# Narrower operands for three groups of small matmuls in a graph-network and expert kernel

## The chip, the cores and the metric

The kernel runs on one core of a Trainium2 chip. The metric is the device time of one execution in microseconds (us). Three executions of the kernel before took 3578.75, 3586.47 and 3586.81 us, median 3586.47. The engines are named PE (TensorE; PEld are its weight loads, LDWEIGHTS), DVE (VectorE), ACT (ScalarE), POOL (GpSimd) and SP (SyncE, which issues DMAs).

## The reference, cut to what matters

A graph layer over 12500 nodes of 256 features and 200000 edges, then a feed-forward layer with 8 experts:

```
x = x + gnn(layernorm(x), src, dst, edge_weight)
    # msgs = edge_weight * xn[dst]; agg = segment_sum(msgs, src)
    # h = relu(bn(((1+eps)*xn + agg) @ W1 + b1)); h = relu(bn(h @ W2 + b2))
x = x + ffn(layernorm(x))
    # H = gelu(x @ W1 + b1); probs = softmax(H @ Wg + bg); out = probs[top] * (H @ Wd[top] + bd[top])
```

The edges come sorted by `dst`. The change touches only the segment sum's preparation: which message goes to which bucket of 128 target nodes, and how it is sent there.

## The kernel before, in words

The program is a row of stages, each a block in which every engine runs its own list of instructions, ordered by semaphores and written out by hand; there is no scheduler.

**Sort** (function `sort_edges`, about 65 to 566 us of the trace). The edges lie in 112 groups of 14 x 128, in 4 batches of 28 (`BATCH`). For every group n, DVE's `buckets` writes a one-hot tile `hot` (L503). PE's `count(n)` (L639, 4 matmuls: three of 396 columns, one of 198) adds the group's bucket counts into row g = n mod 28 of a PSUM tile; its weights are a slice of `only`, 128 columns of which one is ones. Only rows 0 to 27 of the sum are ever read. DVE's `offsets` turns a batch's counts into start ranks (`offset`, rows 0 to 27, L531 and L532). PE's `rank(n)` then gives each edge its rank, in two halves h of the PSUM tile: for each half two matmuls of `offset` against `spread` (L660, which picks row g of `offset` and copies it to all 128 rows) and two of `hot` against `rank` (L664), accumulated in the same banks. DVE's `highest(n)` reduces each half (L538). A half is overwritten only after it has been reduced, so PE's first half of n+1 waits for DVE's first reduction of n, and the reduction waits for L664. In a batch PE's order is rank(n), then count(n+27); the last batch has no counts.

**Send** (`send_messages`, about 566 to 1404 us). For each of the 112 groups: `sort` (L883, 14 matmuls) finds for each output slot the edge that belongs in it, ACT copies the result, `turn_local` (L893, one matmul with 16 weight columns) turns it, ACT writes its 16 rows into `localT` (L963), `cast` (L902, two halves of 8 matmuls against `spread`) copies each of the 16 rows to all 128 rows, DVE compares them to a one-hot `pick` (L839), and `gather` (L915, 4 x 8 matmuls) picks the rows of a window that SP loads. ACT moves the result out of PSUM (L948) and POOL sends it with four indirect DMAs a group (L796). PE's list for a group is: cast half 0, gather 2 and 3 of the group before with `sort` between them, turn_local, cast half 1, gather 0 and 1.

The stages after (collect, two linear layers, gate, experts) are not touched. Lines of them that the prediction reads: L1808 and L1857 (matmuls with 128 contraction rows and 128 weight columns), L1817 and L1818 (16 weight columns), L1831 (16 contraction rows), L1844 (128 by 128), all in `gate`; and in the sort L647, L649, L650, a chain of small matmuls at the start of each batch. The trace writes a matmul's contraction rows and weight columns as 128\*128 ahead of the moving operand's shape.

Ahead of all this `offset` (L437, DVE) and `localT` (L785, POOL) are set to zero in full, as the matmuls read all 128 of their rows.

Of the kernel before, what the change touches and what calls it, by code (L numbers as in the profile page):

```python
# [7 lines left out]
F16 = mybir.dt.float16  # L8
BF16 = mybir.dt.bfloat16
I32 = mybir.dt.int32  # L10
ALU = mybir.AluOpType
ACT = mybir.ActivationFunctionType
AX = mybir.AxisListType

P = 128
# [19 lines left out]
GE = GT * P  # L35
# [130 lines left out]
class Edges:  # L166

    def __init__(self, m):

        self.of_bucket = m.sb("of_bucket", [P, NB, 2], BF16)
        self.of_row = m.sb("of_row", [P, P, 2], BF16)
        self.of_slot = m.sb("of_slot", [P, QJ, 2], BF16)
        self.of_run = m.sb("of_run", [P, RUNS], F16)
        self.run = m.sb("run", [P, QS])
        self.down = m.sb("down", [P, 1])
        self.ident16 = m.sb("ident16", [P, P], BF16)
        self.ones = m.sb("ones", [P, P])
        self.below = m.sb("below", [P, P])
        self.change = m.sb("change", [P, P])  # L180
        self.rank = m.sb("rank", [P, P], BF16)
        self.only = m.sb("only", [P, BATCH - 1 + P], BF16)
        self.spread = m.sb("spread", [P, BATCH, P], F16)
        self.far = m.sb("far", [P, 1])

        self.bucket = m.sb("bucket", [P, NG, GT], BF16)
        self.vals = m.sb("vals", [P, NG, T2, VALS, 2], BF16)
        self.row = m.sb("row", [P, NG, GT], BF16)
        self.slot = m.sb("slot", [P, NG * T2, VALS, 2], BF16)

        self.dest = m.sb("dest", [P, NG, QS], I32)
        self.run_node = m.sb("run_node", [P, NG, QS])

        self.first = m.sb("first", [NB, NG])
        self.bases = m.sb("bases", [1, NG], I32)
# [5 lines left out]
def sort_edges(nc, c, k, x, src, dst, weight, gnn_eps, table):  # L201

    with ExitStack() as ctx:
# [21 lines left out]
        of_row = m.sb("of_row", [P, P, 2], I32)  # L225
        of_run = m.sb("of_run", [P, RUNS], I32)
        run = m.sb("run", [P, QS], I32)
        only = m.sb("only", [P, BATCH - 1 + P], I32)
        equal = m.sb("equal", [P, P])
        tiles = m.sb("tiles", [BATCH, T2, NB, 2])  # L230
        pairs = m.sb("pairs", [BATCH, T2, NB])
        upto = m.sb("upto", [BATCH, T2 + 1, NB])
        offset = m.sb("offset", [P, T2, NB, 2], F16)
        need_i = m.sb("need_i", [BATCH, NB], I32)
        need = m.sb("need", [BATCH, NB])
        base = m.sb("base", [BATCH, NB])
# [23 lines left out]
        nsrc, ndst, nw, nbits, nf = (raw[0:NG, 2 * GE * n:2 * GE * (n + 1)].bitcast(dt)  # L260
                                     for n, dt in enumerate((I32, I32, F32, I32, F32)))
        flat = raw[0:NG, 10 * GE:16 * GE].rearrange("p (a e) -> p a e", a=1 + VALS)
        spread = raw[:, 16 * GE:16 * GE + 2 * BATCH * P].bitcast(I32).rearrange("p (a m) -> p a m", a=BATCH)

        x_in = [m.sem(f"x_in{s}") for s in range(2)]
        edge_in = m.sem("edge_in")
# [39 lines left out]
        with nc.Block() as block:  # L306
# [46 lines left out]
            @block.gpsimd  # L353
            def _(pool):
                pool.memset(nsrc[96:NG, :], NO_SOURCE).then_inc(pads_set, 1)
                pool.memset(nw[96:NG, :], 0.0).then_inc(pads_set, 1)
                pool.wait_ge(pads_set, 2)
                pool.iota(ramp[:], [[1, P]], base=0, channel_multiplier=-1).then_inc(iotas, 1)
                pool.iota(line[:], [[1, P]], base=0, channel_multiplier=0).then_inc(iotas, 1)
                pool.iota(down[:], [[0, 1]], base=0, channel_multiplier=1).then_inc(iotas, 1)  # L360
                pool.iota(rev[:], [[-1, NE]], base=NE, channel_multiplier=0).then_inc(iotas, 1)
                pool.iota(of_bucket[:], [[1, NB], [0, 2]], base=0, channel_multiplier=0).then_inc(iotas, 1)
                pool.iota(of_row[:], [[1, P], [0, 2]], base=0, channel_multiplier=0).then_inc(iotas, 1)
                pool.iota(of_run[:], [[1, RUNS]], base=0, channel_multiplier=0).then_inc(iotas, 1)
                pool.iota(run[:], [[P, QS]], base=0, channel_multiplier=1).then_inc(iotas, 1)
                pool.iota(only[:], [[1, BATCH - 1 + P]], base=1 - BATCH, channel_multiplier=0).then_inc(iotas, 1)
                pool.iota(spread, [[1, BATCH], [0, P]], base=0, channel_multiplier=-1).then_inc(iotas, 1)
                pool.wait_ge(iotas, 10)

                def rest(i, s):  # L370

                    pool.wait_ge(hi_ready, i + 1)
                    pool.tensor_tensor(both[:, s, :, D:2 * D], xn[:, s], both[:, s, :, 0:D].bitcast(F32),
                                       ALU.subtract).then_inc(lo_ready, 1)

                with pool.Fori(0, LAST // 2, 1) as i:
                    rest(2 * i, 0)
                    rest(2 * i + 1, 1)
                rest(LAST, 0)
# [44 lines left out]
            def _(dve):  # L424
# [9 lines left out]
                dve.memset(c.ones16[:], 1.0)  # L434
                dve.memset(k.ones[:], 1.0)
                dve.memset(upto[:, 0, :], 0.0)
                steps.link(dve.memset(offset[:], 0.0))  # L437
                dve.tensor_copy(k.of_bucket[:], of_bucket[:])
                dve.tensor_copy(k.of_row[:], of_row[:])
                dve.tensor_copy(k.of_slot[:], of_row[:, 0:QJ, :])  # L440
# [72 lines left out]
                def offsets(b):  # L513

                    steps.restart()
                    mine = slice(b * BATCH, (b + 1) * BATCH)
                    dve.wait_ge(counted, (b + 1) * BATCH)
                    steps.link(dve.tensor_copy(tiles[:].rearrange("g a b u -> g a (b u)"), counts[0:BATCH, 0:T2, 0:2 * NB]))
                    steps.link(dve.tensor_tensor(pairs[:], tiles[:, :, :, 0], tiles[:, :, :, 1], ALU.add))
                    for a in range(T2):  # L520
                        steps.link(dve.tensor_tensor(upto[:, a + 1, :], upto[:, a, :], pairs[:, a, :], ALU.add))
                    steps.link(dve.tensor_scalar(need_i[:], upto[:, T2, :], float(RUN - 1), None, ALU.add))
                    steps.link(dve.tensor_scalar(need_i[:], need_i[:], 2, None, ALU.arith_shift_right))
                    dve.tensor_copy(need[:], need_i[:]).then_inc(need_ready, 1)
                    dve.wait_ge(need_turned, b + 1)
                    dve.tensor_copy(runs[:, mine], ranks[0:NB, 0, 0:BATCH]).then_inc(runs_ready, 1)
                    dve.wait_ge(first_done, b + 1)
                    dve.tensor_copy(k.first[:, mine], ranks[0:NB, 4, 0:BATCH])
                    steps.link(dve.tensor_scalar(base[:], ranks[0:BATCH, 2, 0:NB], float(RUN), 1.0 - SCALE, ALU.mult, ALU.add))
                    steps.link(dve.tensor_tensor(pairs[:], upto[:, 0:T2, :], base[:].unsqueeze(1).to_broadcast([BATCH, T2, NB]), ALU.add))  # L530
                    dve.tensor_copy(offset[0:BATCH, :, :, 0], pairs[:])  # L531
                    dve.tensor_tensor(offset[0:BATCH, :, :, 1], pairs[:], tiles[:, :, :, 0], ALU.add).then_inc(offset_ready, 1)  # L532

                def highest(n):

# [82 lines left out]
            def _(pe):  # L618
# [14 lines left out]
                def count(n):  # L633

                    g = n % BATCH
                    pe.wait_ge(hot_ready, n + 1)
                    for a in range(0, T2, 2):
                        many, mine = pair_of(g, a)
                        ins = pe.matmul(counts[:, a:a + many, 0:2 * NB], k.only[:, BATCH - 1 - g:BATCH - 1 - g + P], mine,  # L639
                                        start=(g == 0), stop=(g == BATCH - 1))  # L640
                    ins.then_inc(counted, 1)

# [62 lines left out]
def send_messages(nc, c, k, table, messages):  # L705

    SLOTS = 4
    with ExitStack() as ctx:
# [3 lines left out]
        of_slot = m.sb("of_slot", [P, 2, T2 * VALS, QJ, 2], BF16)  # L712
        found = m.sb("found", [P, 2, VALS, QJ])
        local = m.sb("local", [P, 2, QJ], BF16)
        localT = m.sb("localT", [P, 2, P], F16)
        weight = m.sb("weight", [P, 2, QJ])
        pick = m.sb("pick", [P, QJ, P], F32R)
        window = m.sb("window", [P, SLOTS, 2 * D], F32R)
# [12 lines left out]
        found_ready = m.sem("found_ready")  # L731
        turned = m.sem("turned")
        localT_ready = m.sem("localT_ready")
        localT_clear = m.sem("localT_clear")
        cast_done = m.sem("cast_done")
        pick_ready = m.sem("pick_ready")
        window_in = [m.sem(f"window_in{s}") for s in range(SLOTS)]
# [27 lines left out]
        with nc.Block() as block:  # L765
# [16 lines left out]

            @block.gpsimd
            def _(pool):
                pool.memset(localT[:], 0.0).then_inc(localT_clear, 1)  # L785
                pool.memset(zeros[:], 0.0).then_inc(zero_set, 1)
                for s in range(SLOTS):
                    pool.memset(msg[:, s, :, :, ROW_W + 1:ROW], 0.0).then_inc(pads_set, 1)
# [85 lines left out]
            def _(pe):  # L874
# [20 lines left out]
                def cast(i, d, h):  # L895

                    if h == 0:
                        pe.wait_ge(localT_ready, i + 1)
                    if h == 1 or later(i, 1):
                        pe.wait_ge(pick_ready, 2 * i + h)  # L900
                    for b in range(QJ // 2):
                        ins = pe.matmul(ps_local[:, b, :], k.spread[:, h * (QJ // 2) + b, :], localT[:, d, :], start=True, stop=True)  # L902
                    ins.then_inc(cast_done, 1)

                def gather(i, s, turn, q):
# [35 lines left out]
            def _(act):  # L941
# [17 lines left out]
                def take_turned(i, d):  # L959
                    act.wait_ge(turned, i + 1)  # L960
                    if later(i, 2):
                        act.wait_ge(cast_done, 2 * (i - 1))
                    act.activation(localT[0:QJ, d, :], ps_turned[0:QJ, 0:P], ACT.Copy).then_inc(localT_ready, 1)  # L963

                def group(i, s, turn):
                    prev = (i - 1, (s - 1) % SLOTS, turn if s > 0 else turn - 1)
# [9 lines left out]
                    keep(i, s, turn, 1)  # L976

                take(0, 0)
                act.wait_ge(localT_clear, 1)
                take_turned(0, 0)  # L980
                all_groups(act, group)
                keep(NG - 1, SLOTS - 1, TURNS - 1, 2)
# [1213 lines left out]
```

## Time and profile before

| | us |
|---|---|
| median of three executions | 3586.47 |
| the profiled execution | 3586.81 |
| span of the trace | 3585.0 |
| PE busy | 2979.3 (83%) |
| PE weight loads | 2445.8 (68%) |
| DVE busy | 2553.1 (71%) |
| ACT busy | 1208.6 (34%) |
| POOL busy | 781.5 (22%) |
| L660 matmuls, 336 of 396 columns and 112 of 198 | 109.9 + 31.1 |
| L639 matmuls, the same numbers | 94.8 + 32.3 |
| L902 matmuls, 1792 | 145.8 |

Busy times are sums over the whole span; matmuls overlap in a pipeline and their ends are modelled, so the busy time of a group of matmuls is more than the time it holds the engine. The distance from the start of one matmul to the start of the next is read for that. What the table does not tell is who waits for whom in a stage; that is read from the waits and from stretches in order of time.

### The profile page before, as it was taken

The page shows a single profiled execution, that of the slowest core. Times are in us where ns is not written, and L with a number is a line of the kernel's source. Part 1 is how long each engine was busy: PE and PEld are TensorE (multiplying, and loading weights), DVE is VectorE, ACT ScalarE, POOL GpSimd, SP SyncE. Part 2 cuts the span into 40 slices and gives each one's busy share as a digit, 9 for nine tenths or more (in the row PEclk, how much of TensorE's full clock was granted, in tenths as well). Part 3 has the DMA queues.
Part 4 walks back from the last instruction along what each step waited for, and adds up shares of the span by engine and source line. Part 5 has one row for each costly group of instructions (what it writes and reads, how often), then busy time and mean ns, then how long its engine had stood idle before and what let it go on. Part 6 is the DMA issues. An engine that isn't in the chain of part 4 may idle for free. (4 is left out here: it accounts for less than half of the span.)

```text
span 3585.0 us, 67096 instructions
## 1 busy us (share of the span) xinstructions
PE 2979.3 (83%) x20000; PEld 2445.8 (68%) x20001; DVE 2553.1 (71%) x6181; ACT 1208.6 (34%) x2051; POOL 781.5 (22%) x731
## 2 busy tenths in 40 slices
PE   2666667888888886999999999896898889659998
PEld 1233336777777776888888888444676767559998
DVE  5999977777777775777777777335778787676665
ACT  2221103655656653000000000264454545353332
POOL 1211103555555553000000000000122222212222
PEclk9777887999999998999999999998999999879999
DMA  2323105878888887999999999001233334266664
GB/s 75 140 89 105 56 1 195 312 298 308 311 310 308 318 310 278 329 331 329 332 330 330 334 328 332 7 0 32 111 148 135 147 135 160 119 221 210 211 210 146
DMA packets 214716, 751.08 MB, mean 210 GB/s; under 512 B 28411, under 2 KB 64549, under 8 KB 189430
## 3 DMA queue, kind: packets, MB, share of 16 engines
q1 hardware_dynamic: 130694, 446.18, 36.8%
q0 software_dynamic: 83952, 304.02, 21.7%
q8 instruction: 37, 0.61, 0.1%
q14 instruction: 33, 0.27, 0.0%
HBM read 411.44 MB, written 353.16 MB: 213 GB/s over the span
## 5 line engine op out<-in xcount | busy, mean ns | idle before, releaser
L1214 PE MATMUL coll_ps_sum<-coll_rows,coll_hot 128*128 128x256 f32 x3724 | 823.9, 381 | 18.4 <-DVE coll_hot L1155 18.3
L1214 PEld LDWEIGHTS coll_ps_sum<-coll_rows,coll_hot 128*128 128x128 f32 x3724 | 702.3, 191 | 111.1 <-DVE coll_hot L1155 20.3
L1155 DVE TENSOR_SCALAR coll_hot<-coll_nodes,coll_rows 128x128 f32<-128x128 f32 x1862 | 494.7, 342 | 228.0 <-PE coll_ps_sum L1214 165.6
L915 PE MATMUL send_ps_msg<-send_window,send_pick 128*128 128x256 f32 x3584 | 537.7, 299 | 23.6 <-ACT send_msg L948 17.4
L948 ACT ACTIVATE send_msg<-send_ps_msg 128x1024 f32<-128x1024 f32 x448 | 456.4, 1026 | 279.2 <-PE send_ps_msg L915 196.9
L796 POOL DMA_INDIRECT messages<-send_msg,send_to x448 | 469.7, 1048 | 369.6 <-ACT send_msg L948 213.1
L915 PEld LDWEIGHTS send_ps_msg<-send_window,send_pick 128*128 128x128 f32 x3584 | 472.2, 199 | 29.8 <-ACT send_msg L948 19.1
L839 DVE TENSOR_SCALAR send_pick<-send_ps_local,edges_down 128x1024 fp32r<-128x1024 f32 x224 | 287.6, 1284 | 199.7 <-PE send_ps_local L902 143.4
L1247 ACT ACTIVATE nodes_hid<-coll_ps_turned 128x256 f32 (+1 forms) x98 | 37.5, 383 | 811.2 <-PE coll_ps_turned L1059 811.2
L2130 PE MATMUL exp_ps_y<-exp_w_hi,exp_hT_hi 128*128 x840 | 246.5, 293 | 1.0 <-DVE exp_hT_lo L2082 1.0
L2130 PE MATMUL exp_ps_y<-exp_w_hi,exp_hT_lo 128*128 x840 | 238.1, 283 | 0.0
L2130 PE MATMUL exp_ps_y<-exp_w_lo,exp_hT_hi 128*128 x840 | 237.9, 283 | 0.0
L1629 ACT ACTIVATE gate_act_h<-gate_ps_h,gate_b_sb 128x512 f32<-128x512 f32 x200 | 137.3, 686 | 290.1 <-PE gate_ps_h L1857 289.1
L1566 POOL IOTA gate_token_i<- 128x4 int32 x1 | 0.1, 131 | 1044.1 <-POOLq L1292 1044.1
L1575 POOL DMA_INDIRECT regions<-gate_pay,gate_where_i x100 | 109.9, 1099 | 522.0 <-DVEq L1740 499.2
L538 DVE TENSOR_REDUCE sort_place<-sort_banks 128x8 f32<-128x784 f32 x224 | 186.0, 866 | 20.5 <-PE sort_banks L664 18.5
L2026 ACT ACTIVATE exp_hT_hi<-exp_ps_t 128x1024 fp32r<-128x1024 f32 x105 | 107.7, 1026 | 263.7 <-PE exp_ps_t L2119 263.7
L660 PE MATMUL sort_banks<-sort_offset,edges_spread 128*128 128x396 f16 x448 | 121.5, 358 | 68.0 <-DVE sort_place L538 53.3
L1696 DVE TENSOR_TENSOR gate_act_lo<-gate_act_h,gate_act_hi 128x512 fp32r<-128x512 f32 x200 | 139.4, 697 | 51.0 <-ACT gate_act_hi L1630 50.4
L2002 POOL DMA_INDIRECT out_dram<-exp_res,exp_token x105 | 103.2, 983 | 332.5 <-DVE exp_res L2101 330.6
L2082 DVE TENSOR_TENSOR exp_hT_lo<-exp_ps_t,exp_hT_hi 128x1024 fp32r<-128x1024 f32 x105 | 128.6, 1225 | 60.1 <-ACT exp_hT_hi L2026 60.1
L1705 DVE COPY gate_pay<-gate_ps_b 128x512 f32<-128x512 f32 x200 | 138.0, 690 | 45.2 <-PE gate_ps_b L1808 35.0
(300 smaller groups left out, 5177.0 us busy)
## 6 DMA issues: line engine op xcount, KB each, us to landing
coll_rows<-messages SPq DMA_DIRECT2D x98, 1300.0 KB, 7.5
coll_rows<-messages SPq DMA_DIRECT2D x98, 1170.0 KB, 7.4
exp_pay<-regions SPq DMA_DIRECT2D x105, 646.0 KB
send_window<-node_table SPq DMA_DIRECT2D x112, 256.0 KB
node_table<-sort_both SPq DMA_DIRECT2D x25, 1024.0 KB, 4.3
coll_own<-node_table SPq DMA_DIRECT2D x98, 256.0 KB, 4.5
sort_xt<-in_x_dram SPq DMA_DIRECT2D x24, 512.0 KB, 3.8
gate_xt<-in_x_dram SPq DMA_DIRECT2D x24, 384.0 KB
```

The source lines that it names most:

```text
L538: dve.tensor_reduce(place[:, n % BATCH, 2 * a0:2 * a1].rearrange("p (a u) -> p a u", u=2), ranks[:, a0:a1, 0:2 * NB].rearrange("p a (b u) ...
L796: pool.indirect_dma_start(out=runs_out[:, :], out_offset=bass.IndirectOffsetOnAxis(ap=to[:, s, q:q + 1], axis=0), in_=msg[:, s, q, :, :].r ...
L839: dve.tensor_scalar(pick[:, h * (QJ // 2):(h + 1) * (QJ // 2), :], ps_local[:], k.down[:, 0:1], None, ALU.is_equal).then_inc(pick_ready, 1)
L915: ins = pe.matmul(ps_msg[:, q % 2, a, :], pick[:, q * RUN + a, :], window[:, s, part * D:(part + 1) * D], start=(part == 0), stop=(part == 1))
L948: act.activation(msg[:, s, q, :, 0:D], ps_msg[:, q % 2, :, :], ACT.Copy).then_inc(kept, 1)
L1155: ins = dve.tensor_scalar(hot[:, j, :], nodes[:], rows[:, s, j, ROW_ID:ROW_ID + 1], rows[:, s, j, ROW_W:ROW_W + 1], ALU.is_equal, ALU.mult)
L1214: ins = pe.matmul(ps_sum[:, s, 0:D], hot[:, j, :], rows[:, s, j, 0:D], start=(j == 0), stop=(j == CJ - 1))
L1629: act.activation(act_h[:, k % 2, :], ps_h[:, k % 2, :], ACT.Gelu, bias=b_sb[:, k:k + 1])
L1696: dve.tensor_tensor(act_lo[:, k % 2, :], act_h[:, k % 2, :], act_hi[:, k % 2, :].bitcast(F32), ALU.subtract).then_inc(act_lo_ready, 1)
L1705: dve.tensor_copy(pay[:, s, :, k * P:(k + 1) * P], ps_b[:, k % 2, :, :]).then_inc(back_ready, 1)
L2082: dve.tensor_tensor(hT_lo[:, s], ps_t[:, s], hT_hi[:, s].bitcast(F32), ALU.subtract).then_inc(hT_ready, 1)
L2130: ins = pe.matmul(ps_y[:, s, 0:D], h[:, s, k, :], w[:, ds(e, 1), k, :].rearrange("p o f -> p (o f)"), start=(k == 0 and h is hT_hi and w i ...
```

## The change

The order of the instructions on each engine stays as it was, and their number too but for two memsets. What changes is how many rows or columns they cover:

- `rank`'s L660 reads the 28 rows of `offset` and `spread` that hold data, in place of 128 rows of which 100 are zero.
- `cast`'s L902 reads the 16 rows of `localT` and `spread` that hold data, in place of 128.
- `count`'s L639 uses 28 weight columns and writes 28 rows of PSUM, in place of 128.
- `offset` and `localT` shrink to 28 and 16 partitions; their memsets (L437, L785) and the semaphore `localT_clear` go. The iota and compares that build `only` and `spread` get smaller.

```diff
-        self.only = m.sb("only", [P, BATCH - 1 + P], BF16)
-        self.spread = m.sb("spread", [P, BATCH, P], F16)
+        self.only = m.sb("only", [P, 2 * BATCH - 1], BF16)
+        self.spread = m.sb("spread", [BATCH, BATCH, P], F16)
...
-        offset = m.sb("offset", [P, T2, NB, 2], F16)
+        offset = m.sb("offset", [BATCH, T2, NB, 2], F16)
...
-                steps.link(dve.memset(offset[:], 0.0))
...
-                    dve.tensor_copy(offset[0:BATCH, :, :, 0], pairs[:])
-                    dve.tensor_tensor(offset[0:BATCH, :, :, 1], pairs[:], tiles[:, :, :, 0], ALU.add).then_inc(offset_ready, 1)
+                    dve.tensor_copy(offset[:, :, :, 0], pairs[:])
+                    dve.tensor_tensor(offset[:, :, :, 1], pairs[:], tiles[:, :, :, 0], ALU.add).then_inc(offset_ready, 1)
...
-                        ins = pe.matmul(counts[:, a:a + many, 0:2 * NB], k.only[:, BATCH - 1 - g:BATCH - 1 - g + P], mine,
+                        ins = pe.matmul(counts[0:BATCH, a:a + many, 0:2 * NB], k.only[:, BATCH - 1 - g:2 * BATCH - 1 - g], mine,
...
-        localT = m.sb("localT", [P, 2, P], F16)
+        localT = m.sb("localT", [QJ, 2, P], F16)
...
-                pool.memset(localT[:], 0.0).then_inc(localT_clear, 1)
...
-                        ins = pe.matmul(ps_local[:, b, :], k.spread[:, h * (QJ // 2) + b, :], localT[:, d, :], start=True, stop=True)
+                        ins = pe.matmul(ps_local[:, b, :], k.spread[0:QJ, h * (QJ // 2) + b, :], localT[:, d, :], start=True, stop=True)
...
-                    act.activation(localT[0:QJ, d, :], ps_turned[0:QJ, 0:P], ACT.Copy).then_inc(localT_ready, 1)
+                    act.activation(localT[:, d, :], ps_turned[0:QJ, 0:P], ACT.Copy).then_inc(localT_ready, 1)
...
-                act.wait_ge(localT_clear, 1)
```

## Rows read from the trace of the kernel before

**Rows 1.** Windows: PE, PEld, DVE, ACT, POOL busy (instructions), PE clock, DMA share, GB/s.

```profile
128.00:440.00 312.00, 208.53 (x1019) 99.09 (x1020) 291.27 (x505) 60.03 (x108) 42.49 (x18) 0.81 0.25 87
...
571.00:1395.00 824.00, 675.26 (x7010) 629.81 (x7011) 605.68 (x1002) 485.90 (x778) 463.69 (x442) 0.96 0.82 307
```

**Rows 2.** Waits of DVE, 128 to 509 us: total, times, longest.

```profile
DVE sort_place L538 <- PE sort_banks L664: 18.5, 39, 1.6
```

**Rows 3.** Waits of ACT, 571 to 1395 us.

```profile
ACT send_local L956 <- remote: 56.1, 44, 2.7
```

**Rows 4.** Timeline, one rank and count at full clock: start, length, engine, line.

```profile
423.05 1.64 DVE L538 TENSOR_REDUCE sort_place<-sort_banks 128x8 f32<-128x784 f32 x2
...
423.18 0.77 PE L639 MATMUL sort_banks<-sort_hot,edges_only 128*128 128x396 bf16 x4
...
424.06 0.51 PE L660 MATMUL sort_banks<-sort_offset,edges_spread 128*128 128x396 f16 x2
...
425.39 0.96 DVE L538 TENSOR_REDUCE sort_place<-sort_banks 128x8 f32<-128x784 f32 x1
```

**Rows 5.** Timeline of PE, part of a rank at half clock.

```profile
274.86 0.87 PE L664 MATMUL sort_banks<-sort_hot,edges_rank 128*128 128x396 bf16 x2
```

**Rows 6.** Timeline, the last batch.

```profile
470.70 1.65 DVE L538 TENSOR_REDUCE sort_place<-sort_banks 128x8 f32<-128x784 f32 x2 [0.27 <-PE sort_banks L664]
...
471.73 0.51 PE L660 MATMUL sort_banks<-sort_offset,edges_spread 128*128 128x396 f16 x2 [0.56 <-DVE sort_place L538]
...
472.62 0.97 DVE L538 TENSOR_REDUCE sort_place<-sort_banks 128x8 f32<-128x784 f32 x1 [0.27 <-PE sort_banks L664]
```

**Rows 7.** Groups by line and shape, 0 to 2330 us: count, busy, mean ns.

```profile
L664 PE MATMUL sort_banks<-sort_hot,edges_rank 128*128 128x396 bf16 x336 | 107.6, 378 | 0.0
```

**Rows 8.** Timeline of PE, the send stage: no other width between, then one between.

```profile
602.56 0.40 PE L915 MATMUL send_ps_msg<-send_window,send_pick 128*128 128x256 f32 x2
602.80 0.34 PE L902 MATMUL send_ps_local<-send_localT,edges_spread 128*128 128x128 f16 x3
...
808.06 0.28 PE L915 MATMUL send_ps_msg<-send_window,send_pick 128*128 128x256 f32 x1
808.27 0.22 PE L893 MATMUL send_ps_turned<-edges_ident,send_local 128*16 128x128 bf16 x1
808.42 0.62 PE L902 MATMUL send_ps_local<-send_localT,edges_spread 128*128 128x128 f16 x8
```

**Rows 9.** Timeline of PE in `gate`: full width throughout, then 16 contraction rows.

```profile
2615.49 0.27 PE L1808 MATMUL gate_ps_b<-all_ident,gate_act_h 128*128 128x128 f32 x1
2615.60 0.17 PE L1844 MATMUL gate_ps_p<-gate_chosen,all_after 128*128 128x8 bf16 x1
...
2558.31 0.27 PE L1808 MATMUL gate_ps_b<-all_ident,gate_act_h 128*128 128x128 f32 x1
2558.51 1.05 PE L1831 MATMUL gate_ps_p<-gate_fold,gate_gT 16*128 16x8 f32 x8
2559.49 0.41 PE L1817 MATMUL gate_ps_g<-gate_act_hi,gate_wg_parts 128*16 128x512 f32 x1
```

**Rows 10.** Timeline of PE in `gate`, two matmuls with 16 weight columns.

```profile
2488.50 0.27 PE L1808 MATMUL gate_ps_b<-all_ident,gate_act_h 128*128 128x128 f32 x1
...
2488.84 0.40 PE L1818 MATMUL gate_ps_g<-gate_act_lo,gate_wg_parts 128*16 128x512 f32 x1
2489.07 0.40 PE L1857 MATMUL gate_ps_h<-gate_xnT_hi,gate_w_hi 128*128 128x512 f32 x1
```

**Rows 11.** Timeline of PE at half clock, the chain that starts a batch.

```profile
448.63 0.53 PE L647 MATMUL sort_banks<-all_ident,sort_need 28*99 28x28 f32 x2 [8.24 <-DVE sort_need L524]
449.44 0.53 PE L649 MATMUL sort_banks<-edges_below,sort_runs 99*28 99x99 f32 x2 [0.28 <-DVE sort_runs L526]
449.90 0.54 PE L650 MATMUL sort_banks<-sort_runs,edges_below 99*99 99x28 f32 x2
```

**Rows 12.** Waits of DVE, 0 to 65 us.

```profile
DVE all_eps L451 <- DMA sort_eps_in<-in_L_gnn_eps_dram: 26.2, 1, 26.2
```

More of the change, by code:

```diff
@@ L227, in sort_edges @@
         run = m.sb("run", [P, QS], I32)
-        only = m.sb("only", [P, BATCH - 1 + P], I32)
+        only = m.sb("only", [P, 2 * BATCH - 1], I32)
         equal = m.sb("equal", [P, P])
@@ L262, in sort_edges @@
         flat = raw[0:NG, 10 * GE:16 * GE].rearrange("p (a e) -> p a e", a=1 + VALS)
-        spread = raw[:, 16 * GE:16 * GE + 2 * BATCH * P].bitcast(I32).rearrange("p (a m) -> p a m", a=BATCH)
+        spread = raw[0:BATCH, 16 * GE:16 * GE + 2 * BATCH * P].bitcast(I32).rearrange("p (a m) -> p a m", a=BATCH)
         x_in = [m.sem(f"x_in{s}") for s in range(2)]
@@ L365, in _ @@
                 pool.iota(run[:], [[P, QS]], base=0, channel_multiplier=1).then_inc(iotas, 1)
-                pool.iota(only[:], [[1, BATCH - 1 + P]], base=1 - BATCH, channel_multiplier=0).then_inc(iotas, 1)
+                pool.iota(only[:], [[1, 2 * BATCH - 1]], base=1 - BATCH, channel_multiplier=0).then_inc(iotas, 1)
                 pool.iota(spread, [[1, BATCH], [0, P]], base=0, channel_multiplier=-1).then_inc(iotas, 1)
@@ L733, in send_messages @@
         localT_ready = m.sem("localT_ready")
-        localT_clear = m.sem("localT_clear")
         cast_done = m.sem("cast_done")
```

## The prediction

> **What bounds the kernel now.** I read the windows first, to see which engine fills the touched stages, then the waits of PE and DVE in them, then two or three cycles of each in order of time.
>
> The sort: from 128 to 440 us DVE is busy 291 of 312 us and PE 209 [rows 1], and all of DVE's waits for PE's ranks in the stage are 18.5 us [rows 2]. So DVE sets the pace. How near PE is shows in one cycle at full clock: two starts of L538 are 2.35 us apart with no wait in it [rows 4], while PE's 12 matmuls hold it for 9 x 0.167 + 3 x 0.085 = 1.76 us (two of 396 columns show 0.51 us, that is 0.33 for one with its modelled end and 0.17 or 0.18 from start to start; 198 columns take half). PE has 0.59 us spare. The clock granted in this stretch is 0.81 of full [rows 1], a mix of 2.4 and 1.2 GHz. At half clock two of 396 columns show 0.87 us [rows 5], 0.33 from start to start and 0.54 for the last, so the 12 take 3.47 us, more than DVE's 2.35: there PE sets the pace. How often: L664's mean of 378 ns [rows 7] lies (378 - 330) / (540 - 330) = 0.23 of the way from full to half clock; of 112 ranks that is 26.
>
> In the last batch (28 ranks, no counts) both engines wait in turn: a cycle is 472.62 - 470.70 = 1.92 us, in which PE waits for the first reduction and DVE 0.27 us for the first half's L664 [rows 6].
>
> The send stage: PE is busy 675 of 824 us, the DMA engines 0.82 of the time at 307 GB/s [rows 1], and ACT waits 56.1 us in 44 of 112 groups for something outside the core's engines [rows 3], which by the code (`take`, `keep` on `meta_ready` and `sent`) is a message slot that still has to go out. A group takes 824 / 112 = 7.36 us and leaves PE 1.3 us idle. The sends set most of the pace.
>
> **The price of a change of width.** Nothing is taken off PE: a matmul's stream is its moving columns, which stay 396, 198 and 128. What the change adds is that neighbours in PE's list no longer use the same part of the array. The trace has such neighbours. L915 to L902, both at full width, is 0.12 us from start to start ((602.80 - 602.56) / 2), L915 to L893 is 808.27 - 808.06 = 0.21 [rows 8]: 0.09 more. L893 to L902 is 0.15 for 128 columns, which pass in 0.056 (8 of L902: 0.62 us less a last one of 0.22, over 7): 0.10 more. L1808 to L1844 at one width is 0.11, L1808 to L1831 is 0.20 [rows 9]: 0.09 more; L1831's 8 passes of 0.11 (a weight load of 4-byte numbers each) end at 0.98: 0.10 for entering and leaving beyond the 0.09. All have the weight load starting when the matmul does, in place of ahead of it. I take 0.10 us a switch. Ends: in another place L1808 to L1818 is 0.34 = 0.11 + 0.23, and to L1857 0.23 more, the stream of 512 columns [rows 10]: two switches at no cost (4-byte operands, 16 weight columns). L649 to L650, 449.90 less 449.44 is 0.46 us for two passes of 0.16 (0.53 less 0.37, one with its modelled end): 0.14, at half clock [rows 11]. So 0 to 0.14; the changed matmuls are 2-byte, as L893 is, which lies at 0.10.
>
> The Trainium skill speaks against this change: its page TensorEngine Tiling (Array Packing), under Key Properties, says that changing the tiling mode, not just the tile, drains TensorE. By that rule the sum is the one below, without it zero. This case's trace agrees in two places [rows 8, 9], with 0.09 to 0.10 us, and does not in a third [rows 10]. The same notes (TensorE: Matmul & The Clock Gate, LDWEIGHTS) say that a 32-row weight load takes as long as a 128-row one; by that the narrower operands give nothing back.
>
> **The sum, from the profiled execution's 3586.81 us.**
> 1. Last batch: on the loop [rows 6] lies one switch (L660 to L664 of the first half; the one into L660 falls in PE's idle time, those of the second half in DVE's first reduction). 28 x 0.10 = 2.8 us.
> 2. Ranks at full clock, the other 84: five switches a rank with its count (into and out of L660 twice, into L639) take 0.5 us, and 1.76 + 0.5 = 2.26 is under 2.35. 0 us; without that cover, at 0.14 a switch, 0.1 us each.
> 3. Ranks at half clock: PE sets the pace, so the five switches show: 26 x 0.5 = 13 us. A few such ranks end against one of DVE's long cycles and are made up there; I take 12. Ends: 0, and 26 x 5 x 0.14 = 18.
> 4. The 28 counts ahead of batch 0: one switch, 0. Narrower weights of L639: the load is already hidden by a stream of 0.17.
> 5. Send: cast half 0 gets a switch on each side, cast half 1 one behind it; L893 has its two already. 3 x 112 x 0.10 = 34 us of PE. The cover is the 149 us that PE is idle there, given by the sends. A group that waits for a slot waits less; one that doesn't ends later, and the next wait is shorter. I take a fifth to last: 6 us. Ends 0 and 34.
> 6. L437 goes, ahead of DVE's 26.2 us wait for a DMA [rows 12]: 0. L785 goes at the send's start, while DVE and PE still prepare group 0: 0 to -0.3, taken 0.
>
> Together 2.8 + 12 + 6 = 21 us: 3608 from the profiled execution, and as that lies 0.3 above the median, 3607.
>
> **The rivals.**
> - *No switch costs anything* (2-byte row-wise narrowing behaves as L1817 and L1818 [rows 10]). For it: they are as plain as L1831 [rows 9]. Against: L893 is 2-byte and pays on both sides, L1831 is row-wise and pays. Time: 3586.
> - *Inside the 32-row width weight loads are no longer quick or hidden.* L902 then goes from 0.056 to L1831's 0.11 a matmul: 16 x 112 x 0.055 = 99 us on PE in the send stage. 5.4 + 0.3 + 0.9 us of stream a group against 7.36: half of it, 45 to 50 us, would show, with the 21: 3655. For it: L1831 is the only dense run at that width, and slow. Against: its loads are of 4-byte numbers, and L647 (28 rows) and L650 (99 rows), else alike, take 0.53 and 0.54 for two passes [rows 11].
> - *Not slower: the clock.* PE now holds its work longer between DVE's waits. If the granted clock of 128 to 440 us rose from 0.81 to about 1, PE would no longer set any pace: of the 18.5 us of waits the 10 or so outside the last batch go, the five switches hide under 2.35, the last batch keeps 2.8: 3587 - 9 + 3 = 3581. It decides from about 0.9 on. Against: the stretches at half clock come behind DVE's long cycles and the start of a batch, where PE idles, and those stay.
> - *The clock goes the other way*: all 84 ranks with counts at half clock, 84 x (3.47 + 0.5) = 333 in place of 312 plus the stalls that stay, some 80 to 100 us: 3680.
>
> **How the numbers follow.** Chances: forecast 0.62, free switches 0.18, slow narrow loads 0.12, clock up 0.04, clock down 0.04. The likeliest alone spans 3594 (step 3 half made up, step 5 nothing) to 3635 (0.14 a switch, half of step 5). For 8 in 10 the range takes in the free switches and goes up to the slow loads: 3584 to 3655. A difference of 0.3%, 10.8 us, is what can be told from none. Slower by more: nearly all of the forecast, the slow loads and the clock down, 0.73; within: 0.25; faster: 0.02.
>
> **What the changed profile would show.** Start to start from L915 to L902 and from L902 to L915 0.1 us longer; L660 to L664 0.27 in place of 0.17, their weight loads starting with the matmul; a last batch with cycles of 2.02; between full-clock cycles still 2.35; 128 to 440 us some 12 longer; the send stage 6 longer with PE's idle time down by about 30. The forecast is wrong if L660 to L664 stays at 0.17, if L902's own pace leaves 0.056, or if the granted clock of the sort moves by more than 0.05.

## The result and the profile after

The changed kernel is slower: 3717.25 us (median of four runs, 3707.75 to 3724.35) against 3585.07 for the kernel before, a ratio of 1.0385 with a 95% interval of 1.0353 to 1.0419. The prediction was 3607, with 3584 to 3655 as its range. The direction came out, the size was missed by a factor of six, 132 us in place of 21. The profiled execution took 3724.75 us with a span of 3722.9.

From the profile page of the changed kernel, the lines of busy tenths and of the clock granted to PE in 40 slices of 93 us:

```profile
PE   2789887888888888699999999897889888849998
...
PEclk9555555889888988899999999999999999969999
```

Slices 2 to 7 (93 to 651 us, the sort) stand at 5, the lower of the clock's two levels, while PE is busy 7 to 9 tenths of them. In the kernel before the same stage was a mixture, 0.81 over 128 to 440 us [rows 1].

The windows of the changed kernel (busy time and count of PE, PEld, DVE, ACT, POOL; granted clock, DMA share, GB/s), first the ranks of the first three batches, then the last batch, then the send stage:

```profile
128.00:513.00 385.00, 343.08 (x1028) 81.04 (x1028) 285.87 (x527) 60.03 (x108) 44.24 (x18) 0.50 0.20 70
514.00:588.00 74.00, 74.00 (x217) 13.85 (x216) 47.11 (x54) 0.00 (x0) 0.00 (x0) 0.50 0.00 0
...
652.00:1523.00 871.00, 755.25 (x6953) 673.30 (x6953) 603.51 (x997) 485.00 (x772) 451.88 (x438) 0.90 0.77 289
```

The sort's bound has moved from DVE to PE: DVE was busy 291 of 312 us and is now busy 286 of 385; in the last batch PE is busy all the time, at half clock. For the send stage the window of the kernel before that starts and ends at the same points of the program is 6 us shorter than that of [rows 1]:

```profile
570.00:1388.00 818.00, 669.80 (x6956) 624.41 (x6954) 603.65 (x997) 481.69 (x772) 460.01 (x438) 0.96 0.82 308
```

The stage, 818 us at clock 0.96 before, takes 871 at 0.90 and moves 289 GB/s in place of 308. The first `turn` of the send stage starts at 652.2 us in place of 570.5, its last comes 871.7 us later in place of 818.1: 82 us went into everything up to the end of the sort, 54 into the send stage, and the rest of the kernel is as long as before within 3 us.

Waits of DVE from 128 to 590 us (total, times, longest), and groups of the sort by line and shape (the lines have moved: L663, L659 and L537 were L664, L660 and L538):

```profile
DVE sort_place L537 <- PE sort_banks L663: 115.8, 188, 1.7
```

```profile
L663 PE MATMUL sort_banks<-sort_hot,edges_rank 128*128 128x396 bf16 x336 | 151.2, 519 | 0.0
L659 PE MATMUL sort_banks<-sort_offset,edges_spread 28*128 28x396 f16 x336 | 150.5, 515 | 15.1 <-DVE sort_offset L531 10.9 <-DVE sort_place L537 4.2
```

18.5 us of waits in 39 places [rows 2] have become 115.8 in 188 of the 224 reductions. L663, which the change does not touch, has a mean of 519 ns where L664 had 378 [rows 7].

One cycle of the last batch, PE and then DVE in order of time:

```profile
560.85 0.67 PE L659 MATMUL sort_banks<-sort_offset,edges_spread 28*128 28x396 f16 x2
561.45 0.68 PE L663 MATMUL sort_banks<-sort_hot,edges_rank 128*128 128x396 bf16 x2
562.06 0.84 PE L659 MATMUL sort_banks<-sort_offset,edges_spread 28*128 28x396 f16 x2
562.83 0.84 PE L663 MATMUL sort_banks<-sort_hot,edges_rank 128*128 128x396 bf16 x2
```

```profile
560.95 0.97 DVE L537 TENSOR_REDUCE sort_place<-sort_banks 128x8 f32<-128x784 f32 x1 [0.77 <-PE sort_banks L663]
562.16 0.77 DVE L537 TENSOR_REDUCE sort_place<-sort_banks 128x6 f32<-128x588 f32 x1 [0.24 <-PE sort_banks L663]
563.70 0.97 DVE L537 TENSOR_REDUCE sort_place<-sort_banks 128x8 f32<-128x784 f32 x1 [0.77 <-PE sort_banks L663]
```

The cycle is 563.70 - 560.95 = 2.75 us; it was 1.92 [rows 6]. From L659 to L663 (562.06 to 562.83) two matmuls of 396 columns take 0.77 us, 0.11 more than the 0.66 that two take at half clock. PE has no idle time left in this cycle: its stream at half clock is 6 x 0.33 + 2 x 0.165 = 2.31 us, and the four switches make 0.44 more, together the 2.75.

### The profile page after: what moved, and what is told of

Its sections match the earlier page's. It is cut to its first block and busy times, and to the rows that moved or that the text cites. A ratio compares the mean times of both kernels' runs of the same rounds, so it can differ in the third digit from the quotient of the medians.

```text
span 3722.9 us, 67093 instructions
## 1 busy us (share of the span) xinstructions
PE 3234.4 (87%) x20000; PEld 2467.0 (66%) x20001; DVE 2539.2 (68%) x6180; ACT 1211.8 (33%) x2051; POOL 775.7 (21%) x730
## 5 line engine op out<-in xcount | busy, mean ns | idle before, releaser
L912 PE MATMUL send_ps_msg<-send_window,send_pick 128*128 128x256 f32 x3584 | 576.2, 313 | 19.4 <-ACT send_msg L945 14.1
L793 POOL DMA_INDIRECT messages<-send_msg,send_to x448 | 461.6, 1030 | 431.2 <-ACT send_msg L945 285.9
L912 PEld LDWEIGHTS send_ps_msg<-send_window,send_pick 128*128 128x128 f32 x3584 | 501.4, 210 | 50.4 <-ACT send_msg L945 16.9
L537 DVE TENSOR_REDUCE sort_place<-sort_banks 128x8 f32<-128x784 f32 x224 | 193.6, 871 | 115.8 <-PE sort_banks L663 115.8
L659 PE MATMUL sort_banks<-sort_offset,edges_spread 28*128 28x396 f16 x448 | 168.8, 478 | 15.1 <-DVE sort_offset L531 10.9
L663 PE MATMUL sort_banks<-sort_hot,edges_rank 128*128 128x396 bf16 x448 | 169.8, 483 | 0.0
```

The lines of the kernel that those rows point to most:

```text
L537: dve.tensor_reduce(place[:, n % BATCH, 2 * a0:2 * a1].rearrange("p (a u) -> p a u", u=2), ranks[:, a0:a1, 0:2 * NB].rearrange("p a (b u) ...
L659: pe.matmul(ranks[:, a:a + many, 0:2 * NB], k.spread[:, g, :], offset[:, a:a + many].rearrange("g a b u -> g a (b u)"), start=True, stop=F ...
L663: ins = pe.matmul(ranks[:, a:a + many, 0:2 * NB], k.rank[:], mine, start=False, stop=True)
L793: pool.indirect_dma_start(out=runs_out[:, :], out_offset=bass.IndirectOffsetOnAxis(ap=to[:, s, q:q + 1], axis=0), in_=msg[:, s, q, :, :].r ...
L912: ins = pe.matmul(ps_msg[:, q % 2, a, :], pick[:, q * RUN + a, :], window[:, s, part * D:(part + 1) * D], start=(part == 0), stop=(part == 1))
```

## The experiments

Two theories stood at the start. **A**: each switch of width drains PE, and these pauses also keep the granted clock down. **C**: the clock falls because matmuls that use few of the array's rows keep it down, switch or not. A third, **B**, put the clock on the narrow weights of L639. The price of a switch itself was not in doubt, its share was.

The experiments ran on other chips, most of them on two that take 3600 to 3601 us for the kernel before and about 830 us for its send stage, so each time is compared with the kernel before of its own chip. Where one execution is given, the argument rests on its trace and not on the last microseconds of its time. The batch lengths below run from the start of the first reduction of a batch to that of its last rank. In the traces of the comparison they are 92, 92, 84 and 52 us in the kernel before, and 108, 108, 111 and 74 in the changed one.

**One part alone: the ranks.** L660 reads 28 rows, the rest is as before.

```diff
-  pe.matmul(ranks[...], k.spread[:, g, :], offset[:, a:a + many]...)
+  pe.matmul(ranks[...], k.spread[0:BATCH, g, :], offset[0:BATCH, a:a + many]...)
```

> Only L660 reads 28 rows; L639 and L902 as before. Four switches of width a rank remain of five. Theory A (every switch drains PE, and the pauses keep the clock at half): nearly all of the sort's loss comes back, the last batch as slow as in the changed kernel (cycle 2.75 us against 1.92), granted clock of the sort near 0.5, total +65 to +82 us. Theory B (switches cost 0.10 us, the clock falls for narrow weights of L639): clock of the sort stays near 0.8 and 1.0 in the last batch, total +10 to +20 us.

Measured: 3674.16 us against 3599.85, ratio 1.021 (1.0189 to 1.0231), +74. The batches take 105, 105, 108 and 74 us. Windows of its second and its last batch:

```profile
255.00:360.00 105.00, 104.45 (x321) 29.64 (x320) 81.82 (x158) 20.72 (x39) 14.14 (x6) 0.50 0.26 90
...
506.00:580.00 74.00, 74.00 (x217) 13.85 (x216) 47.14 (x54) 0.00 (x0) 0.00 (x0) 0.50 0.00 0
```

Clock 0.50 in both. L660's narrowing by itself makes nearly all of the sort's loss. B falls. A's numbers came out, but this kernel has both the switches and the few rows, so it can't tell A from C.

**One part alone: the counts.** L639 uses 28 weight columns.

```diff
-  pe.matmul(counts[:, ...], k.only[:, BATCH - 1 - g:BATCH - 1 - g + P], mine, ...)
+  pe.matmul(counts[0:BATCH, ...], k.only[:, BATCH - 1 - g:BATCH - 1 - g + BATCH], mine, ...)
```

> Only L639 uses 28 weight columns; two switches a rank in the first 84, none in the last batch. Theory A: a part of the loss, +5 to +40 us, all in the first three batches, the last batch unchanged at 1.92 us a cycle. Theory B: the clock falls to half through the first three batches, +30 us or more.

Measured: 3602.47 us, ratio 1.0008 (0.9996 to 1.0021): no change. The batches take 92, 91, 84 and 52 us, with clocks of 0.83, 0.86, 0.88 and 0.96. Two switches a rank, weights of 28 columns, all 128 rows in use: neither time nor clock moves beyond what kernels that leave the sort alone show. That is under the lower end that A gave.

**One part alone: the casts.** L902 reads 16 rows.

```diff
-  pe.matmul(ps_local[:, b, :], k.spread[:, h * (QJ // 2) + b, :], localT[:, d, :], ...)
+  pe.matmul(ps_local[:, b, :], k.spread[0:QJ, h * (QJ // 2) + b, :], localT[0:QJ, d, :], ...)
```

> Only L902 reads 16 rows; the sort as before. The changed kernel's send stage is 54 us longer. Theory A and B alike: the whole 54 us come back here (+45 to +60) with the sort unchanged, if the stages do not act on each other; as forecast before the result it would be +6.

Measured: 3647.22 us, ratio 1.0127 (1.0109 to 1.0146), +47. The parts nearly add up: 74 + 3 + 47 = 124 of the 132 us. Window of its send stage:

```profile
570.00:1448.00 878.00, 761.96 (x6958) 681.43 (x6955) 603.79 (x998) 487.16 (x772) 456.35 (x438) 0.88 0.77 287
```

**No switch, half the rows.** 65 rows or columns in all three places; the array's width is then 128 by 128 by the instruction, as before.

```diff
+  k.spread[0:65, g, :], offset[0:65, ...]      # L660
+  counts[0:65, ...], k.only[:, ... + 65]       # L639
+  k.spread[0:65, ...], localT[0:65, d, :]      # L902
```

> L660, L902 and L639 use 65 rows or columns in place of 28, 16 and 28: by the instruction the array's width is then 128 by 128 again, so no switch, with half the array idle in these matmuls. Theory A (the switch is the cause, of the pauses and of the clock): as before, 0 +- 5 us. Theory C (fewer rows in use count as less activity and so lower the clock, switch or not): slower by 20 us or more, with a granted clock of the sort clearly under 0.8.

Measured: 3620.99 us, ratio 1.005 (1.0033 to 1.0067), +21. This decided against A alone: there is no added switch in it and it is slower. The batches take 92, 93, 84 and 69 us, so 17 us of it are in the last batch. C was half right: its lower clock came in the last batch only, while the first three kept 0.78, 0.76 and 0.83. Windows of the second and the last batch and the send stage:

```profile
241.00:334.00 93.00, 71.01 (x322) 36.68 (x321) 87.25 (x158) 20.21 (x37) 14.06 (x6) 0.76 0.29 102
...
456.00:525.00 69.00, 66.82 (x216) 27.80 (x215) 47.12 (x54) 0.00 (x0) 0.00 (x0) 0.50 0.00 0
589.00:1421.00 832.00, 686.27 (x6950) 637.06 (x6951) 602.90 (x997) 482.14 (x772) 452.88 (x438) 0.94 0.80 302
```

The last batch (no L639, so half of its matmuls are narrow) has its whole 69 us at half clock, with cycles of 2.57 us. The send stage takes the 832 us that it takes where L902 is left alone.

**No switch within a rank, all narrow.** L664 contracts 28 rows as well; it leaves out 100 of the 128 rows, so the ranks are others than the reference's.

```diff
-  k.rank[:], mine, start=False, stop=True)
+  k.rank[0:BATCH, :], mine[0:BATCH], start=False, stop=True)
```

> L660 reads 28 rows and L664 too, so that within a rank no width changes; L664 leaves out 100 of the 128 rows of the one-hot tiles, so the ranks it gives are not the reference's, with the same instructions otherwise. The last batch (no L639) has no switch at all. Theory A (switches make the pauses and the pauses take the clock): the last batch at full clock and 1.92 us a cycle. Theory C (few rows in use lower the clock): the last batch at half clock, about 2.57 us a cycle, as 65 rows had it.

Measured: 3651.13 us (one execution) against 3601.02, and in all batches the lower clock: 99, 99, 102 and 69 us. The window of its second batch, and PE of its last:

```profile
248.00:348.00 100.00, 99.30 (x324) 38.63 (x323) 81.81 (x158) 20.70 (x38) 14.03 (x6) 0.50 0.28 95
```

```profile
519.79 0.84 PE L660 MATMUL sort_banks<-sort_offset,edges_spread 28*128 28x396 f16 x2
520.42 0.86 PE L664 MATMUL sort_banks<-sort_hot,edges_rank 28*128 28x396 bf16 x2
521.08 0.70 PE L660 MATMUL sort_banks<-sort_offset,edges_spread 28*128 28x396 f16 x2
521.58 0.70 PE L664 MATMUL sort_banks<-sort_hot,edges_rank 28*128 28x396 bf16 x2
522.36 0.84 PE L660 MATMUL sort_banks<-sort_offset,edges_spread 28*128 28x396 f16 x2
```

A cycle of 522.36 - 519.79 = 2.57 us, without any switch, and 0.66 from L664 to L660 where a switch would make it 0.77. C expected this, A full clock. The first three batches have two switches a rank (into and out of L639) and are 6 us shorter than with L660 alone narrow, which has four.

**Pauses at full width.** All 128 rows, no switch; L664 waits until the half's L660 have ended.

```diff
+  ....then_inc(spreads, 1)                 # on each L660
+  pe.wait_ge(spreads, 4 * n + 2 * h + 2)   # ahead of the half's L664
```

> All 128 rows, no switch, but L664 waits each time until the half's L660 have ended, so PE has a pause of 0.2 us or more in each half, longer than a switch makes. Theory A (pauses take the clock): the sort at half clock. Theory C (rows in use): the granted clock stays near 0.8 and, in the last batch, near 0.96, with cycles there of about 2.1 to 2.2 us.

Measured: 3611.48 us (one execution) against 3601.02. Its window of the last batch, and PE in it:

```profile
458.00:517.00 59.00, 47.50 (x217) 14.69 (x218) 44.74 (x54) 0.00 (x0) 0.00 (x0) 0.97 0.00 1
```

```profile
471.24 0.51 PE L661 MATMUL sort_banks<-sort_offset,edges_spread 128*128 128x396 f16 x2 [0.33 <-DVE sort_place L539]
471.81 0.51 PE L666 MATMUL sort_banks<-sort_hot,edges_rank 128*128 128x396 bf16 x2
472.15 0.42 PE L661 MATMUL sort_banks<-sort_offset,edges_spread 128*128 128x396 f16 x2
```

From L661 to L666 two matmuls take 0.57 in place of 0.35: a pause of 0.22 us, twice that of a switch, in each half. The clock stays at 0.97 and the cycle grows from 1.92 to 2.15 us. The first three batches stay at 0.85 to 0.87. The pauses do not take the clock.

**The switches with more rows.** L660 reads 64 rows: the same four switches a rank.

```diff
+  k.spread[0:64, g, :], offset[0:64, ...]
```

> L660 reads 64 rows: the same four switches a rank as with 28, more than twice the rows in use. At 65 rows and no switch the first three batches kept their clock and only the last lost it. Theory A (switches): the first three batches at half clock, 105 us each, as with 28 rows. Theory C (rows alone): the first three stay near 92, 92 and 84 us with a clock near 0.8, the last at half clock.

Measured: 3633.38 us (one execution) against 3601.02. Batches of 94, 93, 86 and 75 us. The window of its second batch, and PE in a rank at full clock:

```profile
244.00:337.00 93.00, 79.77 (x321) 24.62 (x320) 82.74 (x158) 20.34 (x38) 14.05 (x6) 0.74 0.29 102
```

```profile
300.79 0.51 PE L660 MATMUL sort_banks<-sort_offset,edges_spread 64*128 64x396 f16 x2
301.23 0.51 PE L664 MATMUL sort_banks<-sort_hot,edges_rank 128*128 128x396 bf16 x2
301.67 0.43 PE L660 MATMUL sort_banks<-sort_offset,edges_spread 64*128 64x396 f16 x2
```

From L660 to L664 and from L664 to L660 it is 0.44 us, where it was 0.34 at one width: a switch costs 0.10 us at full clock. Four of them a rank leave the first three batches within 3 us of the kernel before, where with 28 rows the same four make them 13 to 24 us longer. Where C said the batches would stay, they nearly do, at clocks of 0.75, 0.74 and 0.80; only the last falls to half clock throughout, as with 65 rows.

**The switches of the send stage with more rows.** Only L902, 64 rows.

```diff
+  k.spread[0:64, ...], localT[0:64, d, :]
```

> Only L902 changed, to 64 rows: the same three added switches of width a group as with 16 rows, but half the rows in use; 65 rows without a switch left the send stage at 833 us, 16 rows made it 878. If the added switches are what lengthens the send stage (by 34 us of PE time), it is again 40 us or more longer, +35 to +47 in all, with a granted clock near 0.94. If the lower clock of 16 rows is what does it, the stage stays at 828 to 840 us and the whole within 0 to +8 us.

Measured: 3616.24 against 3600.88 us, ratio 1.0045 (1.0029 to 1.0062), +15, which neither case gave: the clock is that of the first, the time lies between them. Its send stage:

```profile
569.00:1418.00 849.00, 722.52 (x6962) 642.30 (x6960) 604.54 (x998) 484.17 (x772) 457.51 (x438) 0.94 0.79 297
```

849 us at a clock of 0.94, where the six kernels of this series that leave this stage alone take 829 to 836 on the chips with 3600 us, at 0.94 to 0.95, and 16 rows take 878 at 0.88. So the three added switches a group, 34 us of PE, show with about 17 (13 to 20), and the rest of the 47, about 30, comes with the lower clock. The gathers, which none of these kernels changes, bear that out. Here they are with 128, 64 and 16 rows in L902 (the first from the kernel with the counts alone changed):

```profile
L915 PE MATMUL send_ps_msg<-send_window,send_pick 128*128 128x256 f32 x3584 | 540.8, 299 | 22.7 <-ACT send_msg L948 12.8
L915 PE MATMUL send_ps_msg<-send_window,send_pick 128*128 128x256 f32 x3584 | 551.9, 303 | 18.2 <-ACT send_msg L948 11.5
L915 PE MATMUL send_ps_msg<-send_window,send_pick 128*128 128x256 f32 x3584 | 579.7, 315 | 16.7 <-ACT send_msg L948 9.9
```

They hold PE 28 us longer with 16 rows than with 64. The split of the 47 still rests on two kernels that differ in the rows and in the clock; that nothing else differs was not tested further.

**Away with the old switches.** The kernel before, with L893's weights padded to 128 columns.

```diff
-  local = m.sb("local", [P, 2, QJ], BF16)
+  local = m.sb("local", [P, 2, P], BF16)      # columns 16 to 127 set to zero once
-  pe.matmul(ps_turned[0:QJ, 0:P], local[:, d, :], ...)
+  pe.matmul(ps_turned[:, 0:P], local[:, d, :], ...)
```

> The kernel before with L893 at full width (128 weight columns, 112 of them zeros), which takes away the two switches a group that the send stage has had all along, 224 of 0.10 us, 22 us of PE. If the switches of the send stage show in its time as those of the change seem to (54 us for 336 of them with a lower clock), it is faster by 5 to 20 us; if the message transfers set the pace and the clock made the loss, 0 to 5 us.

Measured: 3599.71 against 3601.02 us, ratio 0.9994 (0.9983 to 1.0004). PE of its send stage:

```profile
595.32 0.28 PE L916 MATMUL send_ps_msg<-send_window,send_pick 128*128 128x256 f32 x1
595.44 0.23 PE L894 MATMUL send_ps_turned<-edges_ident,send_local 128*128 128x128 bf16 x1
595.51 0.28 PE L903 MATMUL send_ps_local<-send_localT,edges_spread 128*128 128x128 f16 x2
```

The switches are gone (0.12 and 0.07 us where there were 0.21 and 0.15 [rows 8]), and the time is the same. In the kernel before PE waited for ACT ahead of L893 in 89 of the 112 groups, so the first of the two switches mostly cost nothing; that the sends cover the rest is inferred, not shown.

**Work to raise the clock.** The kernel before with 96 more full-width matmuls at the start of each batch, to a part of PSUM that nothing reads (the code is shortened).

```diff
+  if b > 0: pe.wait_ge(reduced, 2 * b * BATCH)
+  for _ in range(80): pe.matmul(ranks[:, 7, 0:2 * NB], k.rank[:], of_row, start=True, stop=True)
...
+  for _ in range(16): ...                  # after the batch's small matmuls
```

> The kernel before with 96 extra full-width matmuls at the start of each batch of ranks, written to a part of PSUM that nothing reads, in PE's idle time of some 15 us there. If rows in use over time set the granted clock, the first ranks of a batch run at full clock (first cycle of the last batch 1.92 in place of 2.57 us), a gain of 1 to 2 us a batch, up to 6 us in all, hard to tell from none; if the extra work delays the small matmuls that it surrounds, 0 to +5 us.

Measured: 3593.69 against 3600.88 us, ratio 0.998 (0.9968 to 0.9993): the first version that beats both kernels, if only by 0.2%. The first cycle of the last batch is 1.92 in place of 2.57 us, and that batch has a granted clock of 1.00. That batch is 0.6 us shorter; the traces do not show where the rest of the 7 us comes from, and the profiled execution, 3600.24 us, does not have it.

**The same, with 28 rows.**

> The extra full-width matmuls at the start of each batch, and L660 at 28 rows. The last batch then starts at full clock, as with all 128 rows. Theory C (rows in use over time set the clock, so 28 of 128 in half of the matmuls is too few): it falls back to half clock within the batch, cycles 2.75 us again. If the low clock were only a matter of how a batch starts, it would stay at full clock: 2.0 us a cycle, last batch 55 us in place of 74.

Measured: 3667.96 us (one execution) against 3586.96. DVE at the start of the last batch, which begins at full clock:

```profile
501.75 1.65 DVE L538 TENSOR_REDUCE sort_place<-sort_banks 128x8 f32<-128x784 f32 x2 [1.04 <-PE sort_banks L674]
503.76 1.65 DVE L538 TENSOR_REDUCE sort_place<-sort_banks 128x8 f32<-128x784 f32 x2 [0.37 <-PE sort_banks L674]
506.44 0.97 DVE L538 TENSOR_REDUCE sort_place<-sort_banks 128x8 f32<-128x784 f32 x1 [1.02 <-PE sort_banks L674]
```

The first cycle, 2.01 us, is the one that the prediction gave for the whole batch (2.02); the second is 2.68, and from there all are 2.75. The low clock is not a matter of how the batch starts: with the 28-row matmuls it is lost within two ranks.

**More of that work**, behind DVE's long cycles too: 14 matmuls in 18 places.

> As the kernel with extra matmuls at the batch starts (which gained 0.2%), with 14 more wherever DVE's long cycle leaves PE idle (18 places). If the clock is what the ranks behind a long cycle lack (3.47 us in place of 2.35), the first three batches get 1 us shorter for each such rank, 5 to 9 us more in all; if the extra work holds up PE, nothing or a loss of 2 to 5 us.

Measured: 3581.61 against 3586.96 us, ratio 0.9984 (0.9973 to 0.9994). In the second batch all ranks now run at full clock (0.97 over the window; no cycle of 3.47 us left), and the batch is 90 us long in place of 92, the others as before. The 5 to 9 us more that were expected did not come. Where the second batch of the kernel before has four cycles of 2.56, 3.47, 2.37 and 5.37 us, 13.8 in all, this one has 2.35, 2.63, 2.35 and 6.16, 13.5 in all. A rank that was slow behind a long cycle was mostly made up against DVE's next one.

## Why the prediction was wrong, step by step

- **The price of a switch: right.** 0.10 us at full clock in two more places (the rank with 64 rows), 0.11 at half clock: with DVE out of the way a rank with its count takes 3.69 us with two switches, 3.91 with four and 4.02 with five, on a stream of 3.47. These are the paces at half clock of the kernels with L660 and L664 at 28 rows, with L660 alone narrow, and of the changed one.
- **Step 2, ranks at full clock hide five switches under DVE's 2.35 us: right as a sum, and empty.** In the kernel with 64 rows the cycles at full clock are 2.35 with four switches; in the changed kernel no rank ran at full clock. (Its "other 84" also counts the ranks of step 3 again; at 0 us each that changed nothing.)
- **Step 3: the term that failed.** The price of 0.5 us a rank held (0.55), the number of ranks did not: 26 at half clock were read from the kernel before, and the change made it all 112. The prediction held the clock fixed at what the old trace had. The first three batches got 16, 16 and 26 us longer, in place of 12 for all three. Most of that is not the slower stream itself but switches that nothing hides any more. Together these batches take 301 us at half clock with two switches a rank, 318 with four, 326 with five, and 267 before: 8 to 9 us for a switch. Carried on to no switch, an estimate, that is 284. So some 16 us are the clock alone and some 42 the five switches. With 64 rows, mostly at full clock, four switches and a slightly lower clock cost these batches 6 us together. The window of the second batch of the changed kernel, beside those of 105 and 100 us above:

```profile
257.00:365.00 108.00, 107.56 (x322) 24.65 (x320) 81.81 (x158) 20.57 (x38) 14.73 (x6) 0.50 0.25 88
```

- **Step 1: the same failure.** One switch on the loop costs what was said (2.01 us, once, at full clock). The batch ran at 2.75: 2.57 - 1.92 = 0.65 us a cycle for the clock, 0.18 for the switches. With PE busy all the time, those that the step put into idle time and into DVE's first reduction are on the path as well: four of 0.11 on a stream of 2.31. Of the batch's 22 us 17 are the clock, 5 the switches.
- **Step 4: right**, as far as the kernel with the counts alone can show it: weights of 28 columns cost and give nothing (1.0008).
- **Step 5: a share that was set too low, and again the clock.** A fifth of the 34 us of PE was to show; with 64 rows about half did, 15 to 17 us. About 30 more came with the clock, 0.88 in place of 0.95. Per group and at full clock the trace has what was forecast, 0.21 from L912 to L899, and PE's idle time fell by about 30 us, from 149 to 116, as forecast too. That this idle time would be enough cover was too much trust in a sum over the stage: the casts are matmuls on which DVE waits. DVE's waits for them before, and from 653 to 1530 us of the changed kernel (where the lower clock adds to them):

```profile
DVE send_pick L839 <- PE send_ps_local L902: 141.3, 117, 6.9
...
DVE send_pick L836 <- PE send_ps_local L899: 206.7, 133, 6.8
```

- **Step 6: not visible**, as said.
- **The rivals.** Free switches and slow narrow loads are both out: L902's own pace stayed at 0.056 us with 16 rows. The clock going down was named, with 0.04 and 3680 us. It is what happened, but it names no cause for the clock to fall, its chance was far too low, and its price has two errors that partly cancel: 80 to 100 us for the first three batches, where 58 came, and nothing for the last batch and the send stage, where 22 and 54 came. The prediction gives no reason for the low chance; the rival beside it argues from a busier PE that the clock might rise. PE was busier, and the clock fell all the same.
- **The signs.** Of the three signs of being wrong that it named, one came: the granted clock of the sort moved by more than 0.05, from 0.81 to 0.50. The cycle of 2.02 for the last batch was seen once, in the first cycle of the kernel that starts it with extra work.

In the last batch of the changed kernel PE is busy 74.00 of 74 us at 1.2 GHz, in that of the kernel with pauses 47.5 of 59 us at nearly 2.4. On the clock the Trainium skill (TensorE: Matmul & The Clock Gate, Part 1: The HAM clock gate) says that the gate is set by how busy PE has recently been. This case's runs differ if that is read as the busy time of the profile, and the measurement decides: here the clock went with the contraction rows in use.

## What to carry to other kernels

Padding a small contraction with zero rows up to the whole array cost PE no time here (a matmul of L902 takes 0.056 us with 128 rows and with 16) and was worth a factor of two in the clock of the sort's last batch; cutting it to the rows that hold data saved nothing. Before a change to operand shapes is costed at the granted clock of the old trace, ask whether it leaves that clock alone. Then ask what the clock was hiding: a switch of array width, 0.1 us, costs next to nothing while another engine sets the pace, and shows in full once a lower clock makes PE the slowest engine. In the first three batches neither part alone was dear, some 6 us for four switches at 64 rows and an estimated 16 for the clock; together they cost 58.

## What the runs showed of the hardware that was not expected

- In these runs the granted clock went with how many contraction rows the matmuls use, whether these hold data or zeros: rows 28 to 127 of `offset` are zeros in the kernel before, and with them the last batch runs at 0.96 of full clock; with 65, 64 or 28 rows in half of its matmuls it runs at 0.50.
- How low it went depended on the rest as well. In the first three batches, where L639 adds matmuls of 128 rows, 65 rows left the clock at 0.76 to 0.83 and 64 at 0.74 to 0.80, and 28 rows took it to 0.50.
- Fewer weight columns did not do the same: 28 of 128 in a third of the matmuls left the clock at 0.83 to 0.88 in the first three batches.
- A busy PE did not keep the clock (74.00 of 74 us at 0.50), and pauses of 0.22 us in each half rank did not take it (0.97).
- With 4-byte operands (`F32R` in the code) and 16 weight columns a switch costs nothing [rows 10], with 2-byte operands and 16 weight columns 0.10 us [rows 8]. Why is open; it was not tried apart.
